# Batches 1 to 6 of the attention and SwiGLU block: from code unrolled in Python to a loop on each engine

## The diff under test

On each of the five engines the Python loop over batches 1 to 6 of the second block becomes a hardware loop. The batch number b is then a register value in the body: the semaphore counts, the slices by batch and the DRAM addresses that hold b are worked out by the engine, and each engine jumps back five times.

```diff
@@ -1258,7 +1258,7 @@
-                for b in range(1, NB - 1):
+                with sp.Fori(1, NB - 1) as b:
                     step(b, False)
                     boundary(b, UNITS)
                 step(NB - 1, True)
@@ -1309,7 +1309,7 @@
                 step(0, False)
-                for b in range(1, NB - 1):
+                with pool.Fori(1, NB - 1) as b:
                     step(b, False)
                 step(NB - 1, True)
@@ -1513,7 +1513,7 @@
                 step(0, False)
                 boundary(0, 0, False)
-                for b in range(1, NB - 1):
+                with pe.Fori(1, NB - 1) as b:
                     step(b, False)
                     boundary(b, UNITS, False)
                 step(NB - 1, True)
@@ -1699,7 +1699,7 @@
                 step(0, False)
                 boundary(0, False)
-                for b in range(1, NB - 1):
+                with act.Fori(1, NB - 1) as b:
                     step(b, False)
                     boundary(b, False)
                 step(NB - 1, True)
@@ -2009,7 +2009,7 @@
                 step(0, False)
                 boundary(0, False)
-                for b in range(1, NB - 1):
+                with dve.Fori(1, NB - 1) as b:
                     step(b, False)
                     boundary(b, False)
                 step(NB - 1, True)
```

## The computation

```python
def _L3_cond_ref(x, t, ...):
    a_alpha = (t @ attn_alpha_w.T)[:, None, :]
    x = x + a_alpha * _attention(_ada_rmsnorm(x, t, attn_gamma_w, attn_beta_w), W_q, W_k, W_v, W_o)
    f_alpha = (t @ ffn_alpha_w.T)[:, None, :]
    return x + f_alpha * _swiglu(_ada_rmsnorm(x, t, ffn_gamma_w, ffn_beta_w), gate_w, hidden_w, out_w, out_b)
```

## Baseline

| | us |
|---|---|
| median of 3 runs | 3080.53 (3079.34 to 3084.17) |
| the profiled execution, its own time | 3080.53 |
| its span in the profile | 3078.8 |
| TensorE (PE) busy | 2769.9, 90% |
| VectorE (DVE) busy | 1908.5, 62% |
| ScalarE (ACT) busy | 1335.8, 43% |
| GpSimd (POOL) busy | 667.7, 22% |

### Its profile

The page is one execution under the profiler, slowest core; times in us unless marked ns, Lnnn a source line. Parts: engine busy times, 40 slices in busy tenths (PEclk is TensorE's granted clock), DMA queues, the critical chain, the costliest instruction groups (busy, mean ns, idle before and its releaser), DMA issues. The chain is left out here.

```text
span 3078.8 us, 45191 instructions
## 1 busy us (share of the span) xinstructions
PE 2769.9 (90%) x17938; PEld 1348.0 (44%) x17938; DVE 1908.5 (62%) x2575; ACT 1335.8 (43%) x1802; POOL 667.7 (22%) x323
## 2 busy tenths in 40 slices
PE   7789999999994376799999999999999999999989
PEld 4334444444442123344544544544544444444434
DVE  4667768768766335477476566566566656656542
ACT  3233323333323216537537536626626725726621
POOL 0300000000000105415305305404504504504400
PEclk9889999999996676799999999999999999999999
DMA  4544344444446240142352252262262262252222
GB/s 172 171 151 161 124 150 160 133 151 155 141 127 202 75 116 14 49 135 72 101 146 69 93 154 69 83 164 69 75 172 76 69 173 74 70 159 74 82 77 89
DMA packets 181405, 353.81 MB, mean 115 GB/s; under 512 B 46576, under 2 KB 104048, under 8 KB 174960
## 3 DMA queue, kind: packets, MB, share of 16 engines
q1 hardware_dynamic: 181232, 351.41, 36.6%
HBM read 280.05 MB, written 54.53 MB: 109 GB/s over the span
## 5 line engine op out<-in xcount | busy, mean ns | idle before, releaser
L1306 POOL TENSOR_TENSOR split_p<-prob,split_p 128x1024 f16<-128x1024 f32 x256 | 548.2, 2145 | 641.2 <-ACT split_p L1575 641.2
L1405 PE MATMUL ps_f<-f_hi,wring 128*128 128x512 f16 x2048 | 666.8, 382 | 12.1 <-DVE f_lo L1867 12.1
L1783 DVE TENSOR_REDUCE q_max<-ps_s 128x1 f32<-128x512 f32 x512 | 348.7, 685 | 116.7 <-PE ps_s L1413 115.1
L1566 ACT ACTIVATE prob<-ps_t 128x512 f32<-128x512 f32 x512 | 299.5, 592 | 266.8 <-PE ps_t L1429 243.8
L432 PE MATMUL ps_u<-h_hi,up_hi 128*128 128x512 f16 x1024 | 392.4, 383 | 10.5 <-DVE h_lo L646 10.5
L433 PE MATMUL ps_u<-h_lo,up_hi 128*128 128x512 f16 x1024 | 392.3, 383 | 0.0
L434 PE MATMUL ps_u<-h_hi,up_lo 128*128 128x512 f16 x1024 | 391.9, 383 | 0.0
L1405 PE MATMUL ps_f<-f_lo,wring 128*128 128x512 f16 x1024 | 390.3, 381 | 0.0
L585 ACT ACTIVATE gelu<-ps_u 128x512 f32<-128x512 f32 x128 | 76.3, 596 | 560.9 <-PE ps_u L434 560.9
L1405 PEld LDWEIGHTS ps_f<-f_hi,wring 128*128 128x128 f16 x2048 | 200.1, 98 | 260.0 <-issue 18.2
L1405 PE MATMUL ps_f<-g_hi,wring 128*128 128x512 f16 x1024 | 311.4, 378 | 0.0
(11 more groups left out here) (212 smaller groups left out, 4531.2 us busy)
## 6 DMA issues: line engine op xcount, KB each, us to landing
ring<-in_hyper SPq DMA_DIRECT2D x128, 512.0 KB, 4.2
wring<-split_gh SPq DMA_DIRECT2D x128, 512.0 KB, 3.3
wring<-split_attn SPq DMA_DIRECT2D x64, 512.0 KB, 4.5
wring<-split_out SPq DMA_DIRECT2D x64, 512.0 KB, 3.8
qs<-split_p SPq DMA_DIRECT2D x96, 128.0 KB, 4.4
ks<-split_p SPq DMA_DIRECT2D x96, 128.0 KB, 5.0
x_next<-in_x SPq DMA_DIRECT2D x8, 1024.0 KB, 6.8
ring<-in_up SPq DMA_DIRECT2D x16, 512.0 KB, 3.9
```

What stands on the lines that cost most here:

```text
L1306: nc.gpsimd.tensor_tensor(p_lo[:, h % 2, two, :], prob[:, two, :], p_hi[:, h % 2, two, :], ALU.subtract).then_inc(p_lo_done, 1)
L1405: mm = nc.tensor.matmul(ps_f[:, bank, :], lo if term == 2 else hi, r_lo if term == 1 else r_hi, start=(q == 0), stop=(q == count - 1))
L1566: nc.scalar.activation(prob[:, kb, :], ps, ACT.Exp, scale=SCORE_SCALE)\
L1783: nc.vector.tensor_reduce(q_max[:, gp % 2, qb, r:r + 1], ps, AX.X, ALU.max)\
```

## Forecast, written ahead of the run

TensorE was taken as the limit in the second block (200.54 us busy of 210). With 0 us gained, jumps about 0 and 3 us for register arithmetic, 3080.5 + 3 gave about 3084 us, 8 in 10 between 3075 and 3108.

## On the chip

The kernel now needs 0.53% more time.

| | before, us | after, us |
|---|---|---|
| median | 3080.53 (3079.34 to 3084.17) | 3096.55 (3095.28 to 3100.91) |
| ratio, 95% interval | | 1.0053 (1.0038 to 1.0067) |
| profiled execution, span | 3080.53, 3078.8 | 3102.0, 3099.9 |

The kernel became 16 us slower. The profiled execution is about 5 us above the median of its kernel, so its difference of 21 us is a little larger than the timed one.

The account below looks back on a forecast made before the run.

Parts of the forecast that it names:

- The likeliest case: Whole kernel: about 3084 us, within 0.2% of the time before, with a chance of 0.50.
- the stated range: Whole kernel: between 3075 and 3108 us, held with 8 in 10.
- the slower case: Whole kernel slower through TensorE's waits in the second block: 3092 us, or about 3105 if more showed; chance 0.42.
- five jumps cost TensorE about 0: Second block, batches 1 to 6: TensorE crosses jumps as in the first block, 0.43 us, no idle time named.
- The register arithmetic: Second block's looped batches: most of it runs while an engine is busy; 3 us left for what shows.
- The mechanism priced for the slower case: Second block: TensorE's about 97 waits in looped batches each grow by four register instructions, 0.12 us; 11 us in all.
- the 3092 to 3105 us given for slower: Whole kernel: 3092 us from longer TensorE waits; about 3105 if waits between single score matmuls, or the jumps, also showed.

## Looking back

### Why the forecast of no change was wrong

The likeliest case of the prediction was 3084 us, within 0.2% of before. The time was 3096.55 us, 0.53% more: inside the stated range, but in the slower case, which had the smaller chance (0.42 for 0.50).

**The step that failed: five jumps cost TensorE about 0.** It was read from the loop in the first block of the same kernel, across whose jump TensorE goes on at once: 0.43 us were read, counted from the first of four transposes, and from the last one (494.37 us) it is 0.11 us. So the jump there is as cheap as said, with a branch of 0.21 us, but that did not carry over. In the second block each jump back held TensorE's sequencer for 5.1 to 6.0 us, and after the queued matmuls had run out it idled: 1.7 to 3.4 us net at each of five jumps, 12.2 us of the 20.5 us that the six batches took longer in the profiled pair. The main cause of the slower kernel is that TensorE stalls for its instructions after each jump back; ScalarE and VectorE do so too, beneath TensorE's stall. With these three unrolled again, and only the sync engine's and GpSimd's loops kept, the kernel took 0.9997 (0.9988 to 1.0005) of the time before; with TensorE alone looped it took 1.0047 (1.0032 to 1.0062).

**What makes a jump dear is the length of the body.** A turn of the first block's loop holds some 725 matmuls and as many weight loads on TensorE; while it runs, not one transfer of instructions is in the trace. A turn in the second block holds 1509 and 1508, and transfers run all the time. With two batches put into one turn of TensorE's loop in the first block (and the odd last batch unrolled), in one execution, its jump took 3.76 us instead of 0.21, 25 transfers of instructions appeared between 383 and 830 us where there had been none, and TensorE idled 3.48 us for issue. Only TensorE's body was changed so. The numbers were to be had before: the counts of matmuls by stretch, and the instruction queues listed stretch by stretch.

The Trainium skill, in "Runtime: NRT & Kernel Launch", section "Instruction fetch mechanics", states that TensorE's instruction memory holds 2048 instructions (128 KiB), and that a taken branch to a target outside the "current 2-page window" forces a fetch before execution can continue. With the 2048 the traces agree for TensorE: about 1450 matmuls and weight loads a turn stay, about 2900 and 3017 don't. Two blocks of 256 instructions, the size that this section of the Trainium skill gives, would not hold the turn of 1450, which jumps back without a transfer, and the measurement decides. The same section of the Trainium skill gives 512 instructions for most other engines, into which ScalarE's and VectorE's bodies (389 and 456 records a turn) would go; the trace shows both stall after their jumps, and there too the measurement decides. In the first block, with 117 and 163 records a turn, they don't stall.

**Three engines stall, and only the longest stall counts.** From the end of its branch to its next record ScalarE took 4.0 to 4.1 us at each of the five jumps (0.2 us in the first block) and VectorE 5.5 to 5.9 us (0.3 us), and with all engines looped the queue that brings the other engines' instructions made 62 transfers over the looped batches, for 33 unrolled and 29 with only the sync engine and GpSimd looped. It would be natural to undo the loop of the engine that is the limit. With TensorE unrolled and the other four looped nothing came back (3105.84 us, 1.0092 of the time before, 1.0063 to 1.0121, for 1.0053 with all looped). ScalarE idled 3.5 us for issue after its jump, its first tanh came 2.3 us late and VectorE's use of it 1.0 us later still, and TensorE waited 2.13 us for the bank of PSUM that VectorE had still to read. With all engines looped these stalls lie beneath TensorE's. With two batches a turn on TensorE alone, the 2.2 us gap behind VectorE stood exactly in the three turns in which TensorE didn't jump.

**The register arithmetic was sized about rightly.** The prediction allowed 3 us for it. In the first looped batch, which no jump precedes, the period grew by 0.8 us, and the small differences sum to 3.5 us over six batches; with TensorE alone looped they vanish, as they do with only the sync engine and GpSimd looped, so they come from ScalarE and VectorE. That they are register instructions is argued.

**The mechanism priced for the slower case was the wrong one.** It had each of 97 waits in the looped batches grow by 0.12 us (the trace lists 84 there). TensorE's waits for neg_max and sq, the longest, went from 18.3 to 19.5 and from 16.3 to 15.7 us. The jumps stood there only as something that might also show, without a price. That the 3092 to 3105 us given for slower held the measured time is luck.

**The rest.** In the profiled pair 6.9 of the 20.5 us are busy time of the same matmuls, at the lower clock of the two. Behind the long gap in the first block's doubled loop the half clock was granted for 3.4 us, and that batch, with 10.2 us of it in all for 3.4 in its neighbours, took 117.8 us for 110.9. Whether the gaps in the second block bring more of it in general isn't settled: with only TensorE looped the gaps are as large and the trace has less time at half clock (20.5 us from the end of batch 1 on) than the kernel before (30.7 us). TensorE's second gap, 19 matmuls after the first, fits a next piece of program that is still on its way: that matmul began 1.4 to 1.6 us after the end of the next 16 KB transfer at all five jumps, and at the third, where the matmuls before it ran at half clock, hardly a gap was left. That is read from the trace; no run tested it. The branch takes 3.8 us in one place and 5 to 6 in the other mainly because the instruction transfer inside it began 1.4 us after it in the first and 2.0 to 3.2 us in the second; why it began later is open. Of ScalarE and VectorE, neither was unrolled without the other; their shares are read from the trace.

### What to carry to other kernels

Before a loop is judged free because another one in the kernel is, compare the instructions in one turn and look at the instruction queues in the stretch: here the loop that turned without a transfer jumped back in 0.21 us, and with transfers running TensorE, ScalarE and VectorE, the engines with long bodies, stalled at each jump (about 4 us of time per jump in the profiled pair, clock and all). Unrolling gave the time back here, but only on all stalling engines together, since undoing TensorE's loop alone uncovered the others' stalls. Fewer, longer turns did not pay here: with two batches in each turn the kernel took 1.0064 of the time before, on TensorE alone as on four engines, for 1.0053 with one.

### What the runs showed of the hardware beyond that

- A compare-and-branch took 0.045 us on ScalarE and 0.06 us on VectorE even where the engine then stood 3.5 us and more for its next instruction: on these two the stall is in the time after the branch, on TensorE in the branch's own duration.
- A 128x16 operation of VectorE took 2.14 us instead of 0.17 when it began 0.01 us after a 2.12 us operation of GpSimd. The Trainium skill, in "SBUF — State Buffer", section "SBUF: two separate sides", states that a GpSimd operation that reads SBUF and a VectorE operation with two inputs in SBUF need the same pair of ports, which the first to start holds for its whole instruction. The trace agrees, as VectorE's ended 0.03 us after GpSimd's. In the kernel with two batches in each turn on four engines TensorE waited 2.1 to 2.3 us longer for it in each of the three turns in which it did not jump, about as much as a saved jump would have given back.
